# A graph and expert network on one core: node distances as one product of 67 rows, and the routing's steps in the graph stage put elsewhere

## The chip, the cores and the metric

The kernel runs on one core of a Trainium2 chip. The metric is device time in microseconds (us) from start to end of the program. The engines are TensorE (PE, with its weight loads as PEld), VectorE (DVE), ScalarE (ACT), GpSimd (POOL) and SyncE (SP), each with its own instruction stream; they meet through semaphores.

## The reference

64 graphs of 128 nodes with 128 features go through two layers, each of a graph part and a part with 8 experts of which each node takes two. Only the graph part of layer 0 and the routing of its experts are touched. Cut to these:

```python
xc = transpose(layernorm(x))                        # features by nodes
h = relu(bn1(conv1d(xc, conv1_w, pad 0)))
h = bn2(conv1d(h, conv2_w, pad 8))                  # 17 taps
x_conv = transpose(relu(h + xc))
s = x @ w_se.T + b_se                               # 3 numbers for each node
sq = sum(s * s)
dist = sq[:, None] + sq[None, :] - 2 * s @ s.T
A = exp(-dist) * adj
msg = relu(x @ w_msg.T + b_msg)
x_nmp = A @ msg
# gated unit of x_conv, x_nmp and x (r, z, n); x = x + its result
xn = layernorm(x) * gamma + beta
logits = xn @ Wr + br                               # top 2 of 8, softmax over the two
```

## The kernel before

The graph stage (layer0, first block) works on 16 groups of four graphs: a tile is 128 partitions by 512 columns (`W`). Each engine has a function `step(g, par)`, written out by hand, and the order in it is the order on the engine; there is no scheduler. Groups 0 to 3 and the last two are written out, the others run in a loop of two groups. All fp32 products with large weights are three products of rounded halves (`mm3`, L116 to L118: hi by hi, hi by lo, lo by hi).

A step is a pipeline over three groups. For group g TensorE computes conv1 (L601), the product with w_se (L602), the transposed adjacency (L607), a part of the r gate, the messages (L615), the distances (L621 to L623), the 17 taps of the second convolution (L629 to L641), gates z and n of x (L646, L647), then the result of group g-1 is turned back (L228), group g+1 turned in (L590), the neighbours' sum taken (L657), and the rest of the gates (L663 to L669). In between the taps it does the routing of group g-2: behind tap 2 it turns the normalised rows (`rows_in`, L237), behind tap 5 it computes the logits (`route_logits`, L245), behind tap 14 the positions in the experts' lists (`positions`, L254 to L260).

The distances need s on three partitions. ScalarE writes `s3` (L703, Identity with the bias) and `s3sq` (L704, Square), and TensorE adds three products with 3 rows each for each of the four graphs: s by s, -0.5 by s squared, s squared by -0.5 (`half3` holds -0.5). ScalarE takes exp of twice the sum. Before the taps TensorE waits for `h1_hi` (ScalarE, L706) and `h1_lo` (VectorE, L778).

VectorE normalises the rows to be routed (`row_norm`, L326 to L335), for which it waits for `r_rstd` from GpSimd (L1210 to L1216, `row_scale`), finishes the gated unit (L308 needs `dx` from GpSimd, L388; L313), prepares the next group, and then ranks the logits (`order_experts`, `choose`, from L340; `seen`, L360, is what the positions wait for) and computes the slots (`place`, L372 to L382). GpSimd sends the eight quarter-rows of group g-2 to HBM by indirect DMA (`send`, L401), adds the shift to x (`shifted`, L880) and computes the scale for group g-1.

Beside this the stage prepares weights of a later stage: SyncE fetches half a block of `w_1` for each group, ScalarE rounds it (L727, `half_hi`), VectorE takes the rest (L814, `half_lo`), and SyncE, which waits for both two groups later, writes them out (L521 to L526), then fetches the inputs of the group and fills a part of `rows` in HBM with a constant (L545).

Of the kernel before, what the change touches and what calls it, by code (L numbers as in the profile page):

```python
# [23 lines left out]
ALU = mybir.AluOpType  # L24
# [4 lines left out]
GB = 4  # L29
# [23 lines left out]
DOUBLE = 4  # L53

# [105 lines left out]
def layer0(nc, io, x_sb, c):  # L160
    with ExitStack() as ctx:
        def sb(name, shape, dt=F32):
# [43 lines left out]
            xT xc xc_hi xc_lo xcb conv1 h1 h1_hi h1_lo s_out s3 s3sq msg_out msg_pre msg adjT am gates_x dist ex  # L206
# [266 lines left out]
        with ExitStack() as inner:  # L473
# [10 lines left out]
            w_se, b_se = own("w_se", [128, 3]), own("b_se", [3, 1])  # L484
            half3 = own("half3", [3, W])
# [9 lines left out]
            s3, s3sq = own("s3", [3, W]), own("s3sq", [3, W])  # L495
# [87 lines left out]
            def _(t):  # L583
# [11 lines left out]

                def step(g, par):
# [5 lines left out]
                    t.matmul(p_s[0:3, :], w_se[:, :], xc[:, par, :], start=True, stop=True).then_inc(sg["s_out"], 1)  # L602
# [14 lines left out]
                    t.wait_ge(sg["s3"], g + 1)  # L617
                    t.wait_ge(sg["s3sq"], g + 1)
                    for b in range(GB):
                        cols = bass.ts(b, N)  # L620
                        t.matmul(p_dist[:, cols], s3[:, cols], s3[:, cols], start=True, stop=False)  # L621
                        t.matmul(p_dist[:, cols], half3[:, cols], s3sq[:, cols], start=False, stop=False)
                        i = t.matmul(p_dist[:, cols], s3sq[:, cols], half3[:, cols], start=False, stop=True)  # L623
                    i.then_inc(sg["dist"], 1)
# [4 lines left out]
                    for k in range(TAPS):  # L629
                        i = mm3(t, four(p_conv[:, :]), conv2_hi[:, bass.ts(k, D)], conv2_lo[:, bass.ts(k, D)],  # L630
                                h1_hi[:, :, k:k + N], h1_lo[:, :, k:k + N], start=k == 0, stop=k == TAPS - 1)
                        if k == TAPS - 1:
                            i.then_inc(sg["conv2"], 1)
                        if has(g - 2) and k == 2:
                            rows_in(t, g - 2, par)
                        if has(g - 2) and k == 5:
                            route_logits(t, g - 2)
                        if has(g - 2) and k == 14:
                            positions(t, g - 2, par)
                            if isinstance(g, int) and g - 2 == EARLY_R:  # L640
                                counts(t, EARLY_R)  # L641
# [35 lines left out]
            def _(a):  # L677
# [17 lines left out]
                def step(g, par):  # L695
# [6 lines left out]
                    a.wait_ge(sg["s_out"], g + 1)  # L702
                    a.activation(s3[:, :], p_s[0:3, :], ACT.Identity, bias=b_se[:, :]).then_inc(sg["s3"], 1)  # L703
                    a.activation(s3sq[:, :], p_s[0:3, :], ACT.Square, bias=b_se[:, :]).then_inc(sg["s3sq"], 1)  # L704
                    a.wait_ge(sg["h1"], g + 1)
                    a.activation(h1_hi[:, :, PAD:PAD + N], four(h1[:, :]), ACT.Copy).then_inc(sg["h1_hi"], 1)  # L706
                    if has(g - 1):
                        new(a, g - 1)
# [7 lines left out]
                    a.activation(ex[:, :], p_dist[:, :], ACT.Exp, scale=2.0).then_inc(sg["ex"], 1)  # L716
                    if has(g - 2):
# [6 lines left out]
                    a.wait_ge(sg[f"half_in{par}"], parity(g, par, 16) + 16)  # L724
                    if has(g - 2):
                        a.wait_ge(sg[f"half_out{par}"], parity(g, par, 32))
                    a.activation(split_1[:, par, 0, :], raw_1[:, par, :], ACT.Copy).then_inc(sg["half_hi"], 1)  # L727
# [18 lines left out]
            def _(v):  # L746
# [27 lines left out]
                def step(g, par):  # L774
# [38 lines left out]
                    v.wait_ge(sg["half_hi"], g + 1)  # L813
                    v.tensor_tensor(split_1[:, par, 1, :], raw_1[:, par, :], f(split_1[:, par, 0, :]), ALU.subtract).then_inc(sg["half_lo"], 1)  # L814
# [19 lines left out]
                v.memset(seen[:, 0, :], 0.0).then_inc(sg["r_seen"], 1)  # L834
                v.memset(reach[:, 0:1], 0.0)
# [4 lines left out]
                v.memset(half3[:, :], -0.5).then_inc(sg["prep_vec"], 1)  # L840
# [28 lines left out]
            def _(p):  # L869
# [1825 lines left out]

def laid_out(a):
# [20 lines left out]
        "w_se": rows(A[p + "w_se"].T), "b_se": rows(A[p + "b_se"].reshape(3, 1)),  # L2717
# [64 lines left out]
```

## Time and profile before

| | us |
|---|---|
| median of 3 runs | 1815.73 |
| lowest, highest | 1811.65, 1817.96 |
| the profiled execution | 1816.75 |
| its span | 1814.9 |
| PE busy | 1563.9 (86%) |
| DVE busy | 1345.4 (74%) |
| ACT busy | 993.8 (55%) |
| POOL busy | 864.4 (48%) |

The span is that from the first to the last instruction of the profiled execution; a share is busy time over the span. The mean granted TensorE clock is 0.915 of 2.4 GHz. The graph stage takes the first 512 us of the span. The chain of waits on the page follows the last 15% of the span or so and doesn't reach this stage, so the stage is read from timelines and windows.

### The profile page before, as it was taken

The numbers are of one execution on the slowest core, as the hardware profiler recorded it, in microseconds if no ns is written. First come the engines' busy times: TensorE is split into PE (matmuls) and PEld (weight loads), VectorE is DVE, ScalarE is ACT, GpSimd is POOL, SyncE is SP. The second block draws the span as 40 slices with busy tenths as digits, with TensorE's granted clock in tenths as the row PEclk, the third lists the DMA queues.
The fourth block names the chain that finished last, engine by engine and source line by source line (L and its number), as shares of the span: only waits on it lengthen the run. The fifth ranks groups of instructions, "written<-read, shape, count | busy, mean of one in ns | idle before, by whom it ended". The sixth has DMA issues, their size and how long they took to land. (4 is left out here: it accounts for less than half of the span.)

```text
span 1814.9 us, 31895 instructions
## 1 busy us (share of the span) xinstructions
PE 1563.9 (86%) x9012; PEld 1294.3 (71%) x9012; DVE 1345.4 (74%) x3674; ACT 993.8 (55%) x2202; POOL 864.4 (48%) x823
## 2 busy tenths in 40 slices
PE   5899999999959992899999995988888639999970
PEld 3677777777747881788888884877777538888860
DVE  3566767676669983888888875799898528877764
ACT  2333232323237884777777774877677326666650
POOL 1135454545433004766666304488777525555550
PEclk9999999999889995999999996999899569999995
DMA  7865555555238872333333201121112146676638
GB/s 206 248 160 150 121 150 119 148 121 148 58 130 254 289 262 76 64 60 59 58 58 58 48 17 35 27 63 53 50 51 64 35 175 230 229 237 234 237 109 278
DMA packets 143064, 234.52 MB, mean 129 GB/s; under 512 B 21142, under 2 KB 77210, under 8 KB 137830
## 3 DMA queue, kind: packets, MB, share of 16 engines
q1 hardware_dynamic: 113878, 198.21, 37.8%
q0 software_dynamic: 28928, 33.87, 7.7%
q10 hardware_dynamic: 144, 1.11, 0.2%
q8 instruction: 49, 0.80, 0.2%
q14 instruction: 65, 0.53, 0.1%
HBM read 126.62 MB, written 91.53 MB: 120 GB/s over the span
## 5 line engine op out<-in xcount | busy, mean ns | idle before, releaser
L2624 POOL DMA_INDIRECT halves<-f_yr,f_xr x156 | 153.1, 981 | 153.5 <-DVE f_yr L2562 114.8
L1463 ACT ACTIVATE a_probs<-a_scores,a_top 128x128 f32<-128x128 f32 x512 | 163.7, 392 | 77.8 <-DVE a_top L1563 76.2
L401 POOL DMA_INDIRECT rows<-g_row,g_slot_i x128 | 130.8, 1022 | 149.7 <-DVE g_slot_i L381 115.4
L1652 POOL DMA_INDIRECT x_sb<-results,slot_at x104 | 162.1, 1559 | 33.3 <-issue 25.0
L1559 DVE SCALAR_TENSOR_TENSOR a_scores<-a_adj,a_w_edge,a_bank 128x128 f32<-128x128 f32 x512 | 143.1, 341 | 33.7 <-PE a_bank L118 33.5
L2301 POOL DMA_INDIRECT rows<-a_row,a_slot_i x128 | 126.9, 991 | 53.3 <-issue 48.2
L1371 PEld LDWEIGHTS a_bank<-a_v_ones,a_probsT 128*128 128x128 f32 x1024 | 125.3, 193 | 0.1
L1371 PE MATMUL a_bank<-a_v_ones,a_probsT 128*128 128x17 f32 x1024 | 124.4, 254 | 0.0
L116 PE MATMUL g_bank<-g_h_hi,g_conv_hi 128*128 128x512 f32 x272 | 120.9, 444 | 0.0
L116 PE MATMUL a_bank<-a_k_blocks,a_q_hi 128*128 128x512 f32 x192 | 115.6, 602 | 0.0
L117 PE MATMUL g_bank<-g_h_lo,g_conv_hi 128*128 128x512 f32 x272 | 115.0, 423 | 0.0
L118 PE MATMUL g_bank<-g_h_hi,g_conv_lo 128*128 128x512 f32 x272 | 114.2, 420 | 0.0
L2551 DVE TENSOR_TENSOR f_work<-f_work,f_bank 128x512 f32<-128x512 f32 x117 | 80.4, 687 | 38.1 <-PE f_bank L118 38.1
L2513 ACT ACTIVATE f_h_hi<-f_work 128x512 fp32r<-128x512 f32 x117 | 74.0, 632 | 61.5 <-DVE f_work L2551 61.5
L2555 DVE TENSOR_TENSOR f_h_lo<-f_work,f_h_hi 128x512 fp32r<-128x512 f32 x117 | 81.2, 694 | 24.8 <-ACT f_h_hi L2513 18.2
L116 PE MATMUL f_bank<-f_xt_hi,f_wt 128*128 128x512 f32 x234 | 96.1, 411 | 3.1 <-DMA f_wt<-w_dram 3.1
L118 PE MATMUL f_bank<-f_xt_hi,f_wt 128*128 128x512 f32 x234 | 92.2, 394 | 0.0
L117 PE MATMUL f_bank<-f_xt_lo,f_wt 128*128 128x512 f32 x234 | 92.0, 393 | 0.0
L1563 DVE TENSOR_REDUCE a_top<-a_scores 128x4 f32<-128x512 f32 x128 | 87.8, 686 | 4.4
L2507 ACT ACTIVATE f_work<-f_bank 128x512 f32<-128x512 f32 x117 | 69.9, 598 | 34.8 <-PE f_bank L118 34.8
L1643 POOL DMA_INDIRECT a_fresh<-results,slot_at x24 | 23.5, 977 | 132.1 <-POOLq L95 125.4
L1996 ACT ACTIVATE a_probs<-a_bank,a_top 128x128 f32<-128x128 f32 x256 | 73.6, 385 | 18.6 <-DVE a_top L2190 18.5
(414 smaller groups left out, 4858.1 us busy)
## 6 DMA issues: line engine op xcount, KB each, us to landing
f_wt<-w_dram SPq DMA_DIRECT2D x39, 1152.0 KB, 7.6
rows<-vacant SPq DMA_DIRECT2D x128, 260.0 KB
f_xr<-rows SPq DMA_DIRECT2D x78, 260.0 KB, 4.1
f_wt<-w_dram SPq DMA_DIRECT2D x39, 513.5 KB, 5.0
results<-f_yr SPq DMA_DIRECT2D x39, 256.0 KB, 4.3
w_dram<-g_split SPq DMA_DIRECT2D x32, 288.0 KB, 2.5
a_k_blocks<-a_k_split SPq DMA_DIRECT2D x128, 64.0 KB
a_k_blocks<-a_k_split SPq DMA_DIRECT2D x64, 128.0 KB
```

The source lines that it names most:

```text
L116: t.matmul(out, w_hi, x_hi, start=start, stop=False)
L117: t.matmul(out, w_hi, x_lo, start=False, stop=False)
L118: return t.matmul(out, w_lo, x_hi, start=False, stop=stop)
L401: p.indirect_dma_start(rows, bass.IndirectOffsetOnAxis(ap=slot_i[:, par, k, b:b + 1], axis=0), row[:, par, b, k, :], None).then_inc(sent[p ...
L1371: i = t.matmul(p_o[b // 2][:, o:o + HD + 1], probsT[:, u % 2, bass.ts(h, N)], v_ones[:, par, b, head * VH // H, :], start=True, stop=True)
L1463: i = a.activation(probs[:, u % 2, bass.ts(h, N)], src[:, bass.ts(h, N)], ACT.Exp, bias=top[:, u % 2, h:h + 1])
L1559: i = v.scalar_tensor_tensor(scores[:, u % 2, bass.ts(h, N)], adj[:, par, b, :], w_edge[:, head:head + 1], p_s[u % 2][:, bass.ts(h, N)], A ...
L1563: v.tensor_reduce(top[:, u % 2, :], four(src[:, :]), AX.X, ALU.max, negate=True).then_inc(sg["top"], 1)
L1652: p.indirect_dma_start(x_sb[:, GB * g + b, :], None, io["results0"], bass.IndirectOffsetOnAxis(ap=c["slot_at"][:, at:at + 1], axis=0), com ...
L2301: p.indirect_dma_start(rows, bass.IndirectOffsetOnAxis(ap=slot_i[:, par, k, b:b + 1], axis=0), row[:, par, b, k, :], None).then_inc(sent[p ...
L2555: v.tensor_tensor(h_lo[:, u % HR, :], h[:, u % 4, :], f(h_hi[:, u % HR, :]), ALU.subtract).then_inc(sg["h_lo"], 1)
L2624: p.indirect_dma_start(halves, bass.IndirectOffsetOnAxis(ap=tile_row(n, b, D + 1, D + 2).bitcast(U32), axis=0), yr[:, n % YR, b, :], None, ...
```

## The change

The three values of s are computed three times, into partitions 0, 32 and 64: `w_se` has 67 columns with zeros between (`thrice`), and so has the bias. ScalarE writes them into `s_pair`, 67 partitions by two halves by 512. The first half holds s in rows 0 to 2, s squared in rows 32 to 34, and -0.5 in rows 64 to 66; the second half holds s, -0.5 and s squared. The rest is zero, set once. The distances are then one product for each graph, with 67 rows.

The distances stand behind tap 1, `rows_in` behind tap 5 (before: 2), the logits behind tap 8 (5), the positions behind tap 15 (14). ScalarE writes `h1_hi` before s, and the rounded half weights behind `ex`. VectorE takes the rest of the half weights before it ranks the logits. GpSimd computes the scale of the routed rows behind six of the eight sends, and shifts x behind all eight.

```diff
+SQ_A, SQ_B, SK = 32, 64, 67
...
+            w_se, b_se = own("w_se", [128, SK]), own("b_se", [SK, 1])
...
+            s_pair = own("s_pair", [SK, 2, W])
...
+                def distances(g):
+                    t.wait_ge(sg["s3"], g + 1)
+                    t.wait_ge(sg["s3sq"], rise(g, 1, 2))
+                    if not has(g - 1):
+                        t.wait_ge(sg["prep_vec"], 1)
+                    for b in range(GB):
+                        i = t.matmul(p_dist[:, bass.ts(b, N)], s_pair[:, 0, bass.ts(b, N)], s_pair[:, 1, bass.ts(b, N)],
+                                     start=True, stop=True)
+                    i.then_inc(sg["dist"], 1)
...
-                    t.matmul(p_s[0:3, :], w_se[:, :], xc[:, par, :], start=True, stop=True).then_inc(sg["s_out"], 1)
+                    t.matmul(p_s[0:SK, :], w_se[:, :], xc[:, par, :], start=True, stop=True).then_inc(sg["s_out"], 1)
...
-                    t.wait_ge(sg["s3"], g + 1)
-                    t.wait_ge(sg["s3sq"], g + 1)
-                    for b in range(GB):
-                        cols = bass.ts(b, N)
-                        t.matmul(p_dist[:, cols], s3[:, cols], s3[:, cols], start=True, stop=False)
-                        t.matmul(p_dist[:, cols], half3[:, cols], s3sq[:, cols], start=False, stop=False)
-                        i = t.matmul(p_dist[:, cols], s3sq[:, cols], half3[:, cols], start=False, stop=True)
-                    i.then_inc(sg["dist"], 1)
...
+                        if k == 1:
+                            distances(g)
-                        if has(g - 2) and k == 2:
+                        if has(g - 2) and k == 5:
                             rows_in(t, g - 2, par)
-                        if has(g - 2) and k == 5:
+                        if has(g - 2) and k == 8:
                             route_logits(t, g - 2)
-                        if has(g - 2) and k == 14:
+                        if has(g - 2) and k == 15:
                             positions(t, g - 2, par)
...
-                    a.wait_ge(sg["s_out"], g + 1)
-                    a.activation(s3[:, :], p_s[0:3, :], ACT.Identity, bias=b_se[:, :]).then_inc(sg["s3"], 1)
-                    a.activation(s3sq[:, :], p_s[0:3, :], ACT.Square, bias=b_se[:, :]).then_inc(sg["s3sq"], 1)
                     a.wait_ge(sg["h1"], g + 1)
                     a.activation(h1_hi[:, :, PAD:PAD + N], four(h1[:, :]), ACT.Copy).then_inc(sg["h1_hi"], 1)
...
+                    a.wait_ge(sg["s_out"], g + 1)
+                    a.activation(s_pair[0:3, :, :], p_s[0:3, :].unsqueeze(1).to_broadcast([3, 2, W]), ACT.Identity,
+                                 bias=b_se[0:3, :]).then_inc(sg["s3"], 1)
+                    a.activation(s_pair[SQ_A:SQ_A + 3, 0, :], p_s[SQ_A:SQ_A + 3, :], ACT.Square, bias=b_se[SQ_A:SQ_A + 3, :]).then_inc(sg["s3sq"], 1)
+                    a.activation(s_pair[SQ_B:SQ_B + 3, 1, :], p_s[SQ_B:SQ_B + 3, :], ACT.Square, bias=b_se[SQ_B:SQ_B + 3, :]).then_inc(sg["s3sq"], 1)
...
                     if has(g + 1):
                         front_norm(g + 1)
+                    v.wait_ge(sg["half_hi"], g + 1)
+                    v.tensor_tensor(split_1[:, par, 1, :], raw_1[:, par, :], f(split_1[:, par, 0, :]), ALU.subtract).then_inc(sg["half_lo"], 1)
...
                     if has(g - 2) and g < NG - 1:
-                        send(p, g - 2, par)
+                        send(p, g - 2, par, 0, 6)
+                    if has(g - 1):
+                        row_scale(p, g - 1)
+                    if has(g - 2) and g < NG - 1:
+                        send(p, g - 2, par, 6, 8)
                     if has(g + 1):
                         shifted(g + 1, 1 - par)
-                    if has(g - 1):
-                        row_scale(p, g - 1)
```

TensorE in the loop over groups, from the message product on, before (the line numbers of the changed kernel are some 10 higher, so L116 there is L117):

```order
L615 MATMUL g_bank<-g_w_msg,g_xc 128x128 x4
L621 MATMUL g_bank<-g_s 128x128
L622 MATMUL g_bank<-g_s3sq,g_half 128x128
L623 MATMUL g_bank<-g_half,g_s3sq 128x128
L621 MATMUL g_bank<-g_s 128x128
```

The same place of the changed kernel:

```order
L625 MATMUL g_bank<-g_w_msg,g_xc 128x128 x4
L117 MATMUL g_bank<-g_h_hi,g_conv_hi 128x512
L118 MATMUL g_bank<-g_h_lo,g_conv_hi 128x512
L119 MATMUL g_bank<-g_h_hi,g_conv_lo 128x512
L117 MATMUL g_bank<-g_h_hi,g_conv_hi 128x512
L118 MATMUL g_bank<-g_h_lo,g_conv_hi 128x512
L119 MATMUL g_bank<-g_h_hi,g_conv_lo 128x512
L598 ISA
L602 MATMUL g_bank<-g_s_pair 128x128 x4
```

The three products for each graph, twelve in all, have become one for each graph, and two taps (three products each) stand in front of them.

ScalarE in the same loop, from the evacuation of conv1 (`g_h`) to the gate's tanh, before; `g_split` is the half weights:

```order
L701 ACTIVATE g_h<-g_bank,g_affine 128x512
L703 ACTIVATE g_s<-g_bank,g_b_se 3x512
L704 ACTIVATE g_s3sq<-g_bank,g_b_se 3x512
L706 ACTIVATE g_h_hi<-g_h 128x4x128
L275 ACTIVATE g_nn<-g_pre_n,cols 128x512
L712 ACTIVATE g_msg<-g_msg_pre 128x512
L716 ACTIVATE g_ex<-g_bank 128x512
L281 ACTIVATE g_r_xc<-g_bank 128x512
L287 ACTIVATE g_row<-g_row 128x4x128
L293 ACTIVATE g_tanh_gap<-g_gap 128x4
L294 ACTIVATE g_tanh_gap<-g_gap 128x4
L727 ACTIVATE g_split<-g_raw 128x576
```

And now:

```order
L705 ACTIVATE g_h<-g_bank,g_affine 128x512
L707 ACTIVATE g_h_hi<-g_h 128x4x128
L711 ACTIVATE g_s_pair<-g_bank,g_b_se 3x1024
L713 ACTIVATE g_s_pair<-g_bank,g_b_se 3x512
L714 ACTIVATE g_s_pair<-g_bank,g_b_se 3x512
L276 ACTIVATE g_nn<-g_pre_n,cols 128x512
L720 ACTIVATE g_msg<-g_msg_pre 128x512
L724 ACTIVATE g_ex<-g_bank 128x512
L728 ACTIVATE g_split<-g_raw 128x576
L282 ACTIVATE g_r_xc<-g_bank 128x512
L288 ACTIVATE g_row<-g_row 128x4x128
```

`g_h_hi` moved ahead of the s values, which are three instructions and not two, and `g_split` ahead of the routing.

GpSimd from one group to the next, before:

```order
L401 DMA rows<-g_row,g_slot_i 69632x130 x8
L880 TENSOR_TENSOR g_xcb<-g_xc,g_affine 128x512
L1210 TENSOR_TENSOR g_r_rstd<-g_r_mv,ln_eps 128x4
L1212 TENSOR_TENSOR g_r_rstd<-g_r_rstd,ln_eps 128x4
L1214 TENSOR_TENSOR g_r_rstd<-g_r_rstd,g_r_mv 128x4
L1216 TENSOR_TENSOR g_r_rstd<-g_r_rstd,minus_half 128x8
L388 TENSOR_TENSOR g_dx<-g_xc,g_nn 128x512
```

And now:

```order
L402 DMA rows<-g_row,g_slot_i 69632x130 x6
L1223 TENSOR_TENSOR g_r_rstd<-g_r_mv,ln_eps 128x4
L1225 TENSOR_TENSOR g_r_rstd<-g_r_rstd,ln_eps 128x4
L1227 TENSOR_TENSOR g_r_rstd<-g_r_rstd,g_r_mv 128x4
L1229 TENSOR_TENSOR g_r_rstd<-g_r_rstd,minus_half 128x8
L402 DMA rows<-g_row,g_slot_i 69632x130 x2
L891 TENSOR_TENSOR g_xcb<-g_xc,g_affine 128x512
L389 TENSOR_TENSOR g_dx<-g_xc,g_nn 128x512
```

The scale `g_r_rstd` moved ahead of the last two sends and of `g_xcb`; `g_dx` is last in both.

## Rows read from the trace of the kernel before

**Rows 1.** Windows of two groups and fourteen: span, busy of each engine (instructions), PEclk, DMA, GB/s.
```profile
269.18:299.00 29.82, 28.25 (x155) 22.42 (x154) 20.91 (x63) 9.70 (x19) 14.50 (x17) 1.00 0.55 137
299.00:330.48 31.48, 31.09 (x155) 24.89 (x154) 21.12 (x63) 9.53 (x19) 14.39 (x17) 0.89 0.52 129
89.32:512.60 423.28, 410.52 (x2137) 326.34 (x2136) 292.25 (x869) 132.95 (x250) 191.83 (x214) 0.95 0.51 129
```

**Rows 2.** Timeline of TensorE in one group: start, length, line, operation, idle before it.
```profile
269.18 1.02 PE L602 MATMUL g_bank<-g_xc,g_w_se 128*3 128x512 f32 x2
...
271.32 1.05 PE L615 MATMUL g_bank<-g_w_msg,g_xc 128*128 128x128 f32 x8
272.30 0.48 PE L621 MATMUL g_bank<-g_s 3*128 3x128 f32 x2
...
275.17 0.50 PE L116 MATMUL g_bank<-g_h_hi,g_conv_hi 128*128 128x512 f32 x1
...
278.76 0.65 PE L237 MATMUL g_bank<-ident,g_row 128*128 128x128 f32 x4 [1.19 <-DVE g_row L335]
...
288.65 0.19 PE L254 MATMUL g_bank<-g_mask,before 128*128 128x32 bf16 x1
...
299.00 1.02 PE L602 MATMUL g_bank<-g_xc,g_w_se 128*3 128x512 f32 x2
```

**Rows 3.** Table of waits, TensorE, 29 to 507 us: total, times, longest.
```profile
PE g_bank L116 <- DVE g_cv_lo L824: 10.7, 15, 4.2
PE g_bank L237 <- DVE g_row L335: 7.1, 7, 1.3
```

**Rows 4.** Windows at and behind the distances of the group at 178.80.
```profile
182.00:185.00 3.00, 3.00 (x25) 2.88 (x26) 1.37 (x3) 1.13 (x3) 2.84 (x4) 0.98 0.88 208
185.00:188.00 3.00, 3.00 (x8) 2.32 (x9) 2.93 (x6) 0.50 (x1) 0.85 (x1) 0.50 0.91 189
```

**Rows 5.** Timeline of ScalarE in the group of rows 2.
```profile
269.84 0.78 ACT L701 ACTIVATE g_h<-g_bank,g_affine 128x512 f32<-128x512 f32 x1
270.50 0.66 ACT L703 ACTIVATE g_s<-g_bank,g_b_se 3x512 f32<-3x512 f32 x1
...
271.64 0.61 ACT L706 ACTIVATE g_h_hi<-g_h 128x512 fp32r<-128x512 f32 x1
```

**Rows 6.** Timeline of ScalarE ahead of the first group.
```profile
20.90 2.02 ACT L740 ACTIVATE g_conv_hi<-g_conv_raw 128x2176 fp32r<-128x2176 f32 x1
```

**Rows 7.** Timeline of VectorE in the group of rows 2.
```profile
272.29 0.69 DVE L778 TENSOR_TENSOR g_h_lo<-g_h,g_h_hi 128x512 fp32r<-128x512 f32 x1 [1.40 <-ACT g_h_hi L706]
...
275.31 1.87 DVE L326 TENSOR_SCALAR g_row<-x_sb,g_r_mv,g_r_rstd 128x128 f32 x4 [1.73 <-POOL g_r_rstd L1216]
...
278.55 0.68 DVE L308 SCALAR_TENSOR_TENSOR g_dx<-g_tz,g_dx 128x512 f32<-128x512 f32 x1
...
286.94 0.16 DVE L360 TENSOR_TENSOR seen<-seen,g_mask_sum 128x8 bf16<-128x8 bf16 x1
...
289.50 0.17 DVE L381 CAST g_slot_i<-g_slot_now 128x8 uint32<-128x8 f32 x1
```

**Rows 8.** Timeline of GpSimd, from the first send of rows 2's group on.
```profile
290.46 1.03 POOL L401 DMA_INDIRECT rows<-g_row,g_slot_i  x1 [7.51 <-DVE g_slot_i L381]
...
299.38 1.35 POOL L401 DMA_INDIRECT rows<-g_row,g_slot_i  x1 [0.30 <-issue]
...
304.78 1.26 POOL L388 TENSOR_TENSOR g_dx<-g_xc,g_nn 128x512 f32<-128x512 f32 x1
```

**Rows 9.** Timeline of VectorE at the end of the second group.
```profile
80.03 0.17 DVE L769 COPY g_split<-g_raw 128x3 f32<-128x3 f32 x1 [1.46 <-DMA g_raw<-in_w]
...
81.31 0.75 DVE L814 TENSOR_TENSOR g_split<-g_raw,g_split 128x576 fp32r<-128x576 f32 x1
81.98 0.74 DVE L817 SCALAR_TENSOR_TENSOR g_cv<-g_bank,g_affine,g_xcb 128x512 f32<-128x512 f32 x1
```

**Rows 10.** Costliest groups of instructions on the page: count, busy, mean ns, idle before.
```profile
L1652 POOL DMA_INDIRECT x_sb<-results,slot_at x104 | 162.1, 1559 | 33.3 <-issue 25.0
```

More of the change, by code:

```diff
@@ L205, in layer0 @@
             r_gate r_twin raw0 raw1 w_hi w_lo w_tail stored0 stored1 half_in0 half_in1 half_hi half_lo half_out0 half_out1 weights conv2_in conv2_head input prep_pool prep_vec split stats pairs squared mean_var var_eps rstd xn
-            xT xc xc_hi xc_lo xcb conv1 h1 h1_hi h1_lo s_out s3 s3sq msg_out msg_pre msg adjT am gates_x dist ex
+            xT xc xc_hi xc_lo xcb conv1 h1 h1_hi h1_lo s_zero s_out s3 s3sq msg_out msg_pre msg adjT am gates_x dist ex
             conv2 cv cv_hi cv_lo nmp nmp_hi nmp_lo gates tr tz hn rn pre_n nn dx zx upd upT added
@@ L483, in layer0 @@
             w_msg, b_msg = own("w_msg", [128, D]), own("b_msg", [128, D])
-            w_se, b_se = own("w_se", [128, 3]), own("b_se", [3, 1])
-            half3 = own("half3", [3, W])
+            w_se, b_se = own("w_se", [128, SK]), own("b_se", [SK, 1])
             tmp = own("tmp", [128, 2])
@@ L494, in layer0 @@
             h1_lo = own("h1_lo", [128, GB, N + 2 * PAD], F32R)
-            s3, s3sq = own("s3", [3, W]), own("s3sq", [3, W])
+            s_pair = own("s_pair", [SK, 2, W])
             ex, am = own("ex", [128, W]), own("am", [128, W])
@@ L701, in step @@
                     a.activation(h1[:, :], p_conv[:, :], ACT.Relu, bias=bn1_shift, scale=bn1_scale).then_inc(sg["h1"], 1)
-                    a.wait_ge(sg["s_out"], g + 1)
-                    a.activation(s3[:, :], p_s[0:3, :], ACT.Identity, bias=b_se[:, :]).then_inc(sg["s3"], 1)
-                    a.activation(s3sq[:, :], p_s[0:3, :], ACT.Square, bias=b_se[:, :]).then_inc(sg["s3sq"], 1)
                     a.wait_ge(sg["h1"], g + 1)
                     a.activation(h1_hi[:, :, PAD:PAD + N], four(h1[:, :]), ACT.Copy).then_inc(sg["h1_hi"], 1)
+                    if not has(g - 1):
+                        a.wait_ge(sg["prep_vec"], 1)
+                    a.wait_ge(sg["s_out"], g + 1)
[3 more added lines that the diff above has]
+                    a.activation(s_pair[SQ_B:SQ_B + 3, 1, :], p_s[SQ_B:SQ_B + 3, :], ACT.Square, bias=b_se[SQ_B:SQ_B + 3, :]).then_inc(sg["s3sq"], 1)
                     if has(g - 1):
@@ L716, in step @@
                     a.activation(ex[:, :], p_dist[:, :], ACT.Exp, scale=2.0).then_inc(sg["ex"], 1)
+                    a.wait_ge(sg[f"half_in{par}"], parity(g, par, 16) + 16)
+                    if has(g - 2):
+                        a.wait_ge(sg[f"half_out{par}"], parity(g, par, 32))
+                    a.activation(split_1[:, par, 0, :], raw_1[:, par, :], ACT.Copy).then_inc(sg["half_hi"], 1)
                     if has(g - 2):
@@ L723, in step @@
                             weight_head(e)
[L724 to L727, printed above, removed]
                     a.wait_ge(sg["cv"], g + 1)
@@ L812, in step @@
                             weight_rest(e)
-                    v.wait_ge(sg["half_hi"], g + 1)
-                    v.tensor_tensor(split_1[:, par, 1, :], raw_1[:, par, :], f(split_1[:, par, 0, :]), ALU.subtract).then_inc(sg["half_lo"], 1)
                     v.wait_ge(sg["conv2"], g + 1)
@@ L834, in _ @@
                 v.memset(seen[:, 0, :], 0.0).then_inc(sg["r_seen"], 1)
+                v.memset(s_pair[:, :, :], 0.0).then_inc(sg["s_zero"], 1)
                 v.memset(reach[:, 0:1], 0.0)
@@ L839, in _ @@
                 v.memset(h1_lo[:, :, :].bitcast(F32), 0.0)
-                v.memset(half3[:, :], -0.5).then_inc(sg["prep_vec"], 1)
+                v.wait_ge(sg["s_zero"], 1)
+                v.memset(s_pair[SQ_B:SQ_B + 3, 0, :], -0.5)
+                v.memset(s_pair[SQ_A:SQ_A + 3, 1, :], -0.5).then_inc(sg["prep_vec"], 1)
                 v.wait_ge(sg["prep_pool"], 2)
@@ L2693, in program, with thrice @@
         layer1_ffn(nc, io, x_sb, x2_sb, c)
+def thrice(m):
+    out = np.zeros((SK, m.shape[1]), np.float32)
+    for at in (0, SQ_A, SQ_B):
+        out[at:at + 3] = m
+    return out
 def laid_out(a):
@@ L2716, in laid_out @@
         "w_msg": rows(A[p + "w_msg"].T), "b_msg": rows(np.broadcast_to(A[p + "b_msg"], (128, D))),
-        "w_se": rows(A[p + "w_se"].T), "b_se": rows(A[p + "b_se"].reshape(3, 1)),
+        "w_se": rows(thrice(A[p + "w_se"]).T), "b_se": rows(thrice(A[p + "b_se"].reshape(3, 1))),
     }
```

## The prediction

> **What bounds the kernel now.** Three views were read, in this order. First the windows of the graph stage. It has 16 groups; I let a group begin where its product with w_se starts on TensorE. A group without a fall of the clock lasts 29.82 us, one with a long fall 31.48 us, and the last fourteen together, from 89.32 to the last gate product, 423.28 us, at a mean granted clock of 0.95 [rows 1]. TensorE is busy in 28.25 of 29.82 us and 410.5 of 423.3 us; VectorE in 20.9 of 29.82, ScalarE in 9.7, GpSimd in 14.5. So the stage is TensorE's.
>
> Second, TensorE's timeline of one clean group [rows 2]: message product from 271.32, the twelve distance products (L621 to L623) from 272.30 until the taps of the second convolution begin at 275.17, the turned routed rows (L237) at 278.76 behind a wait of 1.19, positions (L254) at 288.65, next group at 299.00. The table of waits has just two for TensorE in this stage: 7.1 us for g_row in 7 groups, and 10.7 us for g_cv_lo, 0.39 in an ordinary group [rows 3].
>
> Third, the clock around the distances [rows 4]. In the group that starts at 178.80 TensorE is busy without a gap in 182 to 185, with the three-row products, and in 185 to 188 the grant is 0.50, the level of 1.2 GHz. In the clean group the grant stays 1.00 throughout [rows 1]. There are nine such falls in the last fourteen groups, and each begins in or just behind the distances (rows of the one at 185 stand for all); no other part of a group is followed by one. 5% of 423.3 us is 21 us of TensorE's work lost.
>
> **The change, part by part.**
>
> *Distances.* Gone are twelve products with 3 rows, 275.17 - 272.30 = 2.87 us a group [rows 2]. Added are four fp32 products of 128x128. The row nearest to them is the message product: also four of fp32 128x128, 272.30 - 271.32 = 0.98 us; I add 0.09 for the return to the taps: 1.07. Bounds: 0.90 (four at the pitch of the old ones, 2.87 / 12 = 0.24) and 1.3. Saved: 1.80 us a group.
>
> *What they wait for.* ScalarE now writes h_hi first: g_h ends at 270.62, so h_hi, which started at 271.64, runs from about 270.66 to 271.3 [rows 5]; h_lo on VectorE, 0.69 us, is ready at 272.0 instead of 272.98 [rows 7]. TensorE is there at 272.3: 0.3 us to spare. With the old order the taps would wait 0.7 us, so this move is needed for the first gain. Then come one Identity over 1024 columns and two Squares. From 512 columns in 0.61 to 2176 in 2.02 us a column costs 0.85 ns [rows 5, 6]; so 0.66 + 0.44 = 1.1 us, and two at a pitch of 0.57: done at about 273.5. TensorE has done two taps (0.735 each) by 272.35 + 1.47 = 273.8. 0.3 us to spare again; lower bound nothing, upper bound 0.5 us a group if the broadcast from PSUM is slower. I take nothing. The wider w_se (67 columns) streams the same 512 columns: nothing.
>
> *Routed rows.* L326 waited 1.73 us for g_r_rstd and started at 275.31 [rows 7]. GpSimd now makes it behind six sends, not behind eight and g_xcb: the first send is at 290.46, the pitch (299.38 - 290.46) / 7 = 1.27 [rows 8], so six end 7.6 later and the scale 3.0 behind that. With the positions one tap later this is 2.9 us into the next group. VectorE gets to L326 at about 3.9 (behind the message sum), and rows are ready by 7.3 at the latest. TensorE gets to them behind six taps and the distances, 3.17 + 4.4 + 1.07 = 8.6. The 1.19 is gone, with 1.3 us of cover.
>
> *TensorE's own loop* is then 29.82 - 1.80 - 1.19 = 26.83 us. The 0.39 for g_cv_lo stays: its chain behind the last tap is untouched.
>
> *What is late next.* A second loop, which had slack, closes at nearly the same length. GpSimd: first send to the end of g_dx, 304.78 + 1.26 - 290.46 = 15.58 [rows 8], and 0.3 for interrupting the sends once more: 15.9. Now g_dx is late for VectorE (8.2 us into the group, VectorE is there at 7.3; before, it was there at 9.37 and g_dx ended at 7.15). VectorE from L308 to the end of `seen`: 278.55 to 287.10, 8.55 us, and 0.7 for half_lo, now in front of the routing: 9.25 [rows 7]. Positions to the slots: 289.50 - 288.65 = 0.85; slots to the first send: 0.96; two hand-overs 0.1. Sum 27.06. I take a group of 27.1 us; range 26.7 to 27.8.
>
> *Half weights earlier.* ScalarE's part comes behind g_ex, where it sits idle; VectorE's 0.75 us is in the loop above and no longer in front of g_cv. SyncE waits for half_lo, so the fill of `rows` with 8 transfers starts some 6 us earlier in a group. The DMA engines are busy for 0.55 of a group [rows 1], 0.6 in a shorter one; nothing in the stage waits for inputs.
>
> *The clock.* A fall follows the three-row products, and these go; what is left in front of the taps (w_se, transposes, message, 2.4 us with 0.7 of dense products among them) never brought one alone. I take no falls. At full clock fourteen groups of before would be 14 x 29.82 - 0.8 = 416.7, so the falls show as only 6.6 of the 21 us: most of the rest hid in the wait for g_row, which is now gone too.
>
> The rule on this in the Trainium skill, TensorE: Matmul & The Clock Gate, section "Part 1: The HAM clock gate", speaks against me: it halves the clock after the engine was idle and restores it once busy. By it a stretch without a gap brings no fall whatever its products, so swapping the products would take none away (a result like that of the first rival below). This trace does not agree: TensorE has no gap in 182 to 185.
>
> *First two groups.* They end with g_cv behind the last raw weights: landed 80.03, g_cv 81.98, half_lo 0.67 of it between [rows 9]. The landing doesn't move; only that 0.7 is gained, once.
>
> **The sum.** From 89.32 on: 423.2 - (14 x 27.1 - 0.8) = 423.2 - 378.6 = 44.6; with 0.7, 45.3 us. The profiled execution took 1816.75 (span 1814.9): 1771.4. It stands 1.0 above the median of the runs, 1815.73, so **1771 us**.
>
> **Rivals.**
>
> *The falls stay.* If it is not the three rows but the whole stretch ahead of the taps that lowers the clock, or if the denser program gets its own falls, the same 21 us stay and nothing hides them: 1771 + 21 = 1792. Against: clean groups have the same stretch and keep 1.00 [rows 1]. For: only five of fourteen groups are clean.
>
> *The second loop is longer.* Sends at 1.1 instead of 0.96 while the fill runs (the first one takes 1.03), or an Identity late by 0.5: 1 us a group, 1785.
>
> *Slower than before.* The sends now lie on the loop, and the fill starts earlier, beside more of them. An indirect transfer of another stage takes 1559 ns each [rows 10]. If L401's became that slow, 8 x 0.6 = 4.8 us a group, 31.9, and 1771 + 67 = 1838. It decides from 44.6 / 14 / 8 = 0.40 us more a send, 1.36. Against: today's sends already run beside the fill, at 0.96.
>
> *It doesn't do what it says.* The stage ends 45 us sooner, and the next one waits for a transfer instead: 1816. Against: that stage's first rows come after a common stop of all engines.
>
> **How the numbers follow.** Forecast 60%, own range 1764 to 1782 (a group of 26.7 to 27.8). Falls stay 15%, 1792. Longer loop 16%, 1785. Better than 1764: 4%. Slower 3%. No effect 2%. The range 1763 to 1793 leaves out the last three and a little of the second. A difference counts from 0.3% (5.4 us), about what a measurement of this kernel can tell from none: faster 0.94, same 0.02, slower 0.04.
>
> **What would show it.** Groups of about 27.1 us from the third on; granted clock 1.00 in all windows of them; 1 us of distances between taps 2 and 3; no TensorE wait at L238; a new VectorE wait of about 1 us for g_dx, and one of TensorE of 0.2 for `seen` or the mask. I am wrong if the clock falls in the groups again, if TensorE waits for g_s_pair, or if the sends lengthen.

## The result, and the profile after

| us | before | after |
|---|---|---|
| median of 4 runs | 1816.83 | 1771.53 |
| lowest, highest | 1811.65, 1817.96 | 1766.23, 1773.65 |
| the profiled execution | 1816.75 | 1770.79 |
| its span | 1814.9 | 1768.9 |

The changed kernel is faster: the ratio is 0.9752, with a 95% interval from 0.9723 to 0.9781. The forecast was 1771 us, and the profiled execution took 1770.79. The sum agrees better than its terms: two of them were wrong by some 5 us each, in opposite directions. That they cancel is luck.

Busy time over the whole span, from the page of the changed kernel:

```profile
PE 1506.9 (85%) x8756; PEld 1248.8 (71%) x8756; DVE 1338.9 (76%) x3676; ACT 1015.2 (57%) x2218; POOL 864.0 (49%) x823
```

TensorE is busy for 57 us less. Windows of the changed kernel (columns as in [rows 1]): two groups, all groups from the third to the start of the last, and the end of the second group:

```profile
254.83:281.90 27.07, 26.14 (x138) 20.76 (x137) 20.13 (x63) 11.04 (x20) 14.45 (x17) 1.00 0.58 150
281.90:309.00 27.10, 26.13 (x139) 20.83 (x138) 20.17 (x63) 10.89 (x20) 14.16 (x17) 1.00 0.60 150
93.52:444.72 351.20, 340.08 (x1783) 270.45 (x1782) 264.71 (x808) 142.44 (x248) 181.04 (x201) 1.00 0.60 151
84.00:92.00 8.00, 5.88 (x15) 4.66 (x16) 4.61 (x15) 2.09 (x4) 2.11 (x4) 0.57 0.94 319
```

Against [rows 1]: a group lasts 27.1 us in place of 29.82, or 31.48 with a long fall, and the granted clock is 1.00 in every one of these groups. But the third group starts at 93.52, not at 89.32 as before. The last row is why: the clock is at 0.57 there.

TensorE in the group that starts at 227.75, to be laid beside [rows 2]:

```profile
227.75 1.02 PE L612 MATMUL g_bank<-g_xc,g_w_se 128*67 128x512 f32 x2
...
229.76 1.05 PE L625 MATMUL g_bank<-g_w_msg,g_xc 128*128 128x128 f32 x8
...
232.33 1.16 PE L602 MATMUL g_bank<-g_s_pair 67*128 67x128 f32 x8
...
233.24 0.48 PE L117 MATMUL g_bank<-g_h_hi,g_conv_hi 128*128 128x512 f32 x1
...
236.16 0.60 PE L238 MATMUL g_bank<-ident,g_row 128*128 128x128 f32 x4
...
245.31 0.19 PE L255 MATMUL g_bank<-g_mask,before 128*128 128x32 bf16 x1 [0.58 <-DVE g_mask L351]
```

The distances take 233.24 - 232.33 = 0.91 us. The turned rows (L238) wait for nothing; the positions (L255) wait 0.58 for the mask, in eleven groups, where 0.2 was foreseen. The table of waits, TensorE from 29 to 480 us and VectorE's longest one from 93 to 446 us, says how often (compare [rows 3]):

```profile
PE g_bank L117 <- DVE g_cv_lo L832: 21.7, 16, 10.4
PE g_bank L255 <- DVE g_mask L351: 6.0, 11, 0.6
PE g_bank L407 <- DVE seen L361: 0.2, 1, 0.2
...
DVE g_dx L309 <- POOL g_dx L389: 27.0, 11, 2.5
```

Why the mask is late stands in the timelines of ScalarE, GpSimd and VectorE in the same group (compare [rows 5, 7, 8]):

```profile
229.24 0.63 ACT L707 ACTIVATE g_h_hi<-g_h 128x512 fp32r<-128x512 f32 x1
229.77 1.09 ACT L711 ACTIVATE g_s_pair<-g_bank,g_b_se 3x1024 f32<-3x1024 f32 x1
...
231.59 0.68 ACT L714 ACTIVATE g_s_pair<-g_bank,g_b_se 3x512 f32<-3x512 f32 x1
...
231.33 1.03 POOL L402 DMA_INDIRECT rows<-g_row,g_slot_i  x1 [0.20 <-DMA rows<-vacant]
232.67 1.45 POOL L402 DMA_INDIRECT rows<-g_row,g_slot_i  x1 [0.30 <-issue]
...
235.15 1.29 POOL L389 TENSOR_TENSOR g_dx<-g_xc,g_nn 128x512 f32<-128x512 f32 x1
...
247.99 1.03 POOL L402 DMA_INDIRECT rows<-g_row,g_slot_i  x1 [7.10 <-DVE g_slot_i L382]
...
236.47 0.69 DVE L309 SCALAR_TENSOR_TENSOR g_dx<-g_tz,g_dx 128x512 f32<-128x512 f32 x1 [2.45 <-POOL g_dx L389]
...
242.01 0.75 DVE L807 TENSOR_TENSOR g_split<-g_raw,g_split 128x576 fp32r<-128x576 f32 x1
...
245.06 0.18 DVE L351 TENSOR_SCALAR g_mask<-g_rank 128x32 bf16<-128x32 f32 x1
245.55 0.16 DVE L361 TENSOR_TENSOR seen<-seen,g_mask_sum 128x8 bf16<-128x8 bf16 x1
...
247.04 0.17 DVE L382 CAST g_slot_i<-g_slot_now 128x8 uint32<-128x8 f32 x1
```

This is the second loop: first send (247.99), eight sends, shift, `g_dx` 15.53 us later (236.44 + 27.08 - 247.99), L309, the ranking, the slots, and 11.52 us after L309's start the next first send. Nothing in it waits except for itself: 15.53 + 0.03 + 11.52 = 27.08.

The end of the second group, VectorE and then TensorE, which is new against [rows 9]:

```profile
67.42 0.69 DVE L309 SCALAR_TENSOR_TENSOR g_dx<-g_tz,g_dx 128x512 f32<-128x512 f32 x1 [2.90 <-POOL g_dx L389]
...
73.62 0.17 DVE L777 COPY g_split<-g_raw 128x3 f32<-128x3 f32 x1
...
82.50 0.17 DVE L777 COPY g_split<-g_raw 128x3 f32<-128x3 f32 x1 [2.10 <-DMA g_raw<-in_w]
...
86.12 0.76 PE L117 MATMUL g_bank<-g_cv_hi,g_small_hi 128*128 128x512 f32 x1 [5.84 <-DVE g_cv_lo L832]
```

The last raw weight is there at 82.50, before at 80.03. TensorE waits 5.84 us for it, and then works at 0.50 until the clock comes back.

**Where the 46.0 us of span come from.** Starts of the third and the last group, the last product of the last group's positions, and what lies behind it, whose code is the same in all the kernels:

| us | third group | last group | last positions | from there to the end |
|---|---|---|---|---|
| before | 89.32 | 481.24 | 554.48 | 1260.4 |
| after | 93.52 | 444.72 | 513.55 | 1255.4 |
| change | 4.20 later | 36.52 earlier | 40.93 earlier | 5.0 shorter |

Thirteen groups gave 391.92 - 351.20 = 40.7, the last group with its routing 4.4, the first two took back 4.2, and the rest of the kernel is 5.0 shorter. Windows of this rest, before and after:

```profile
554.53:1814.90 1260.37, 1067.76 (x6489) 901.27 (x6486) 984.79 (x2617) 816.67 (x1882) 642.21 (x567) 0.91 0.42 121
513.60:1768.90 1255.30, 1062.82 (x6489) 896.68 (x6486) 983.34 (x2617) 816.32 (x1882) 642.69 (x566) 0.91 0.42 122
```

TensorE has the same 6489 products in both, is idle for 192.6 and 192.5 us, and busy for 4.9 us less.

### The profile page after: what moved, and what is told of

It reads as the page before. It is cut to its first block and busy times, and to the rows that moved or that the text cites. A ratio compares the mean times of both kernels' runs of the same rounds, so it can differ in the third digit from the quotient of the medians.

```text
span 1768.9 us, 31429 instructions
## 1 busy us (share of the span) xinstructions
PE 1506.9 (85%) x8756; PEld 1248.8 (71%) x8756; DVE 1338.9 (76%) x3676; ACT 1015.2 (57%) x2218; POOL 864.0 (49%) x823
## 5 line engine op out<-in xcount | busy, mean ns | idle before, releaser
L402 POOL DMA_INDIRECT rows<-g_row,g_slot_i x128 | 134.6, 1052 | 137.0 <-DVE g_slot_i L382 96.7
L117 PE MATMUL a_bank<-a_k_blocks,a_q_hi 128*128 128x512 f32 x192 | 115.0, 599 | 0.0
L117 PE MATMUL g_bank<-g_h_hi,g_conv_hi 128*128 128x512 f32 x272 | 114.2, 420 | 0.1
L118 PE MATMUL g_bank<-g_h_lo,g_conv_hi 128*128 128x512 f32 x272 | 108.3, 398 | 0.0
L119 PE MATMUL g_bank<-g_h_hi,g_conv_lo 128*128 128x512 f32 x272 | 108.1, 397 | 0.0
L117 PE MATMUL f_bank<-f_xt_hi,f_wt 128*128 128x512 f32 x234 | 95.8, 409 | 4.0 <-DMA f_wt<-w_dram 4.0
```

The source lines that it names most:

```text
L117: t.matmul(out, w_hi, x_hi, start=start, stop=False)
L118: t.matmul(out, w_hi, x_lo, start=False, stop=False)
L119: return t.matmul(out, w_lo, x_hi, start=False, stop=stop)
L402: p.indirect_dma_start(rows, bass.IndirectOffsetOnAxis(ap=slot_i[:, par, k, b:b + 1], axis=0), row[:, par, b, k, :], None).then_inc(sent[p ...
```

## The experiments

Each changes one or two things in the changed kernel. Where no ratio is given, the time is one profiled execution, and the kernel before took 1808.9 to 1815.3 beside them (medians). The groups of the stage, not the total, decide these.

**Twelve three-row products, at the new place.**

```diff
                     for b in range(GB):
-                        i = t.matmul(p_dist[:, bass.ts(b, N)], s_pair[:, 0, bass.ts(b, N)], s_pair[:, 1, bass.ts(b, N)],
-                                     start=True, stop=True)
+                        cols = bass.ts(b, N)
+                        t.matmul(p_dist[:, cols], s3[:, cols], s3[:, cols], start=True, stop=False)
+                        t.matmul(p_dist[:, cols], half3[:, cols], s3sq[:, cols], start=False, stop=False)
+                        i = t.matmul(p_dist[:, cols], s3sq[:, cols], half3[:, cols], start=False, stop=True)
```

> The changed kernel, but the distances are again twelve products with three rows (s, s squared and -0.5 in tiles of their own), at the new place behind tap 1. Theory A (the three-row products lower the clock): the falls come back in most groups from the third on; a clean group lasts 27.1 + 1.6 = 28.7 us, one with a fall 1.7 us more for each 3.4 us at the lower level, and the kernel takes about 1808 to 1815. Rival (the whole low stretch in front of the taps did it, and it is now broken up): granted clock 1.00 in all groups, 28.7 us each, 1793.

1797.35 us. Its windows: a clean group, one with a fall, and three stretches at and behind the distances of the second of them (twelve products, 211.93 to 214.7):

```profile
178.96:207.27 28.31, 27.92 (x154) 22.68 (x153) 22.32 (x63) 9.62 (x19) 14.59 (x17) 1.00 0.52 134
207.27:237.19 29.92, 29.51 (x154) 23.72 (x153) 22.44 (x63) 9.71 (x19) 14.62 (x17) 0.94 0.59 148
210.00:213.00 3.00, 2.98 (x18) 2.24 (x18) 2.77 (x8) 1.73 (x4) 2.48 (x4) 1.00 0.72 153
213.00:216.00 3.00, 3.00 (x22) 2.69 (x22) 3.00 (x2) 1.09 (x2) 2.22 (x2) 0.99 0.07 22
216.00:219.00 3.00, 3.00 (x9) 2.31 (x8) 2.86 (x13) 0.07 (x1) 0.20 (x1) 0.50 0.00 0
```

The falls are back, in seven of the thirteen groups from the third to the start of the last (before: eight), with TensorE busy throughout. The falls decide for theory A, but not the size: a clean group needs 28.3 and not 28.7, and just over half of the groups have a fall, so the time is nearer to the rival's 1793 than to 1808.

**The same twelve at the old place**, ahead of the taps (same edit, and `distances(g)` in front of the wait for `h1_hi`).

> The changed kernel with twelve three-row products at their old place in front of the taps; all the other moves of the change are in it. Theory A (rows, not place: three-row products lower the clock): falls in at least half of the groups as in the run with them behind tap 1, 28.3 us a clean group and 29.9 with a fall, 1797. Rival (the place adds to it: more low stretch in one piece): long falls too, 30 us and more in such a group, over 1803.

1807.64 us, which is in the rival's range (over 1803), and so are the 30.1 us of a group with a fall. Clean groups need 28.5; nine of thirteen groups have a fall, against seven in the kernel above. What is added is a wait of 0.4 us a group:

```profile
PE g_bank L604 <- ACT g_s3sq L712: 4.9, 13, 0.4
```

Thirteen groups take 386.1 us here and 380.4 at the new place. So the place adds this wait and perhaps two of the nine falls; at the new place the three-row products bring falls too.

**Twelve products again, but with 67 rows.**

```diff
-                        i = t.matmul(p_dist[:, bass.ts(b, N)], s_pair[:, 0, bass.ts(b, N)], s_pair[:, 1, bass.ts(b, N)],
-                                     start=True, stop=True)
+                        for _ in range(3):
+                            i = t.matmul(p_dist[:, bass.ts(b, N)], s_pair[:, 0, bass.ts(b, N)],
+                                         s_pair[:, 1, bass.ts(b, N)], start=True, stop=True)
```

> The changed kernel with each of the four 67-row products of the distances made three times in a row, so twelve products behind tap 1 again, as many and as long as the three-row ones, but with 67 rows; s_pair and its evacuation unchanged. Theory A: it is the few rows of the old products that lower the clock, not the length of the stretch without 512-column products. Then no falls from the third group on, all groups alike at 28.1 to 28.3 us (26.35 and 1.8), TensorE's clock 1.00: 1771 + 13 x 1.1 = 1785 us. Rival: the stretch of twelve small products lowers the clock whatever their rows. Then falls in about every other group, clean groups of 28.3 us and groups with a fall of 29.9 us, clock 0.96, as with the twelve three-row products at the same place: 1797 us.

1790.79 us. TensorE alone, three stretches at the same place of a group (busy, clock, DMA, GB/s):

```profile
237.00:240.00 3.00, 3.00 (x19) 1.00 0.63 135
240.00:243.00 3.00, 3.00 (x23) 1.00 0.07 22
243.00:246.00 3.00, 3.00 (x17) 1.00 0.00 0
```

and all groups:

```profile
93.67:459.58 365.91, 361.15 (x1992) 293.94 (x1991) 289.00 (x808) 142.47 (x248) 183.17 (x201) 1.00 0.57 145
```

This settles the clock for this place. Number and place of the products are those of the first experiment, and the twelve take 2.7 us against 2.9; their rows differ, and not one of the thirteen groups has a fall (365.91 / 13 = 28.15 us each). Two things differ with the rows and were not tried apart: the three-row products of a graph are added up, and their values aren't mostly zeros. Adding up alone is an unlikely cause, since the taps do it too, at 1.00. The total is 6 above the 1785 expected: the groups account for 0.4 of it, and the part behind the stage, 1260.7 here and 1255.4 in the changed kernel, for 5.3.

**The 67-row product alone**, in the kernel before: distances at the old place, all orders as before.

> The kernel before with only the distances changed: one product of 67 rows a graph, at the old place in front of the taps; all orders as before. Theory A (before, a loop held a clean group at 29.8 us: slots, eight sends, shift, scale, row norm, the wait of TensorE at the turned rows, twelve taps, positions): groups stay at 29.8 us, the wait at the turned rows grows from 1.2 to about 3 us, no falls, about 1805. Rival (each product less shortens the group): 28.0 us a group and 1780.

1803.39 us; groups of 28.9 to 29.5, and TensorE busy for only 26.30 of 29.27 in a clean one. All thirteen groups, and TensorE's waits from 93 to 474 us:

```profile
93.70:473.62 379.92, 347.54 (x1784) 275.38 (x1783) 268.81 (x808) 142.26 (x248) 175.76 (x202) 0.98 0.55 140
PE g_bank L238 <- DVE g_row L336: 12.1, 10, 1.5
PE g_bank L602 <- ACT g_s_pair L711: 11.6, 13, 0.9
PE g_bank L117 <- DVE g_cv_lo L831: 4.7, 13, 0.4
PE g_bank L117 <- DVE g_h_lo L785: 3.9, 13, 0.3
```

TensorE's work shrinks, and the group doesn't follow: it is held by the loop of GpSimd and VectorE, through the turned rows at tap 2 and the positions 12 taps behind them. The expectation had the time right to 2 us and not its parts: the wait at the turned rows is at most 1.5 us and not 3, there is one of 0.9 for `g_s_pair`, and four of the thirteen groups have a fall where none was expected. These falls begin 5.6 to 6.3 us into a group, where those of the kernel before began (5.4 to 7.5), and no three-row product is left. So the rows aren't the only thing that brings falls at the old place.

The other moves are what turns shorter work into time. Thirteen groups took 391.9 us before. The product alone makes them 379.9, the moves alone (the first experiment) 380.4, and both together 351.2: 12.0 and 11.5 us apart, 40.7 together.

**GpSimd in its old order**, all else changed.

```diff
-                        send(p, g - 2, par, 0, 6)
-                    if has(g - 1):
-                        row_scale(p, g - 1)
-                    if has(g - 2) and g < NG - 1:
-                        send(p, g - 2, par, 6, 8)
+                        send(p, g - 2, par)
                     if has(g + 1):
                         shifted(g + 1, 1 - par)
+                    if has(g - 1):
+                        row_scale(p, g - 1)
```

> The changed kernel with GpSimd's old order: all eight sends, then the shift, then the scale. Theory A: the scale comes 6.5 us into the group and not 2.9, the rows are ready at about 9.5 and TensorE is at them at 8.6; it waits about 1 us again, a group lasts 28.0 to 28.3 us and the kernel 1783 to 1787. Rival (three taps more are cover enough): 27.1 and 1771.

1800.46 us, 13 more than expected. The wait is there, but it is 1.8 us a group and not 1, and it brings falls that no expectation had. The wait's row, TensorE's wait in one group, and TensorE's windows around it:

```profile
PE g_bank L238 <- DVE g_row L336: 22.0, 12, 2.3
...
158.58 1.11 PE L238 MATMUL g_bank<-ident,g_row 128*128 128x128 f32 x4 [2.34 <-DVE g_row L336]
...
153.00:156.00 3.00, 3.00 (x16) 1.00 0.49 105
156.00:159.00 3.00, 0.66 (x4) 0.94 0.00 0
159.00:162.00 3.00, 3.00 (x10) 0.50 0.03 8
```

Seven groups have a wait of 2.2 to 2.3 us, and five of them a fall at it; where the wait is 1.7 us or less there is none. Groups with a fall need 30.4 us, the two with the same wait and no fall 29.0 to 29.1, the others mostly 28.45. So a fall costs some 1.3 us here.

**The last two sends behind `g_dx` of the next step.**

```diff
                         gru_diff(p, g - 1, 1 - par)
+                    if has(g - 3):
+                        send(p, g - 3, 1 - par, 6, 8)
...
-                    if has(g - 2) and g < NG - 1:
-                        send(p, g - 2, par, 6, 8)
```

> The changed kernel with the last two sends of a group behind g_dx of the next one on GpSimd. Theory A (the loop over the sends, g_dx, VectorE and the mask holds the group at 27.08): VectorE's wait for g_dx goes, TensorE's wait for the mask (0.5 us) goes, a group lasts 26.5 us and the kernel 1764. Rival (the mask is late for VectorE's own work, not for g_dx): 27.08 stays, 1771.

1762.61 us. Groups of 26.3 to 26.4, and TensorE's only wait from 93 us on is

```profile
PE g_bank L117 <- DVE g_cv_lo L832: 4.7, 13, 0.4
```

So the wait for the mask came from the second loop, and TensorE's own loop is 342.60 / 13 = 26.35 us long.

**The half weights back behind the routing**, on ScalarE and VectorE.

```diff
                         front_norm(g + 1)
-                    v.wait_ge(sg["half_hi"], g + 1)
-                    v.tensor_tensor(split_1[:, par, 1, :], raw_1[:, par, :], f(split_1[:, par, 0, :]), ALU.subtract).then_inc(sg["half_lo"], 1)
...
                             weight_rest(e)
+                    v.wait_ge(sg["half_hi"], g + 1)
+                    v.tensor_tensor(split_1[:, par, 1, :], raw_1[:, par, :], f(split_1[:, par, 0, :]), ALU.subtract).then_inc(sg["half_lo"], 1)
```

> The changed kernel with the half weights back where they were on ScalarE and VectorE, behind the routing. Theory A (on VectorE the rest is either in the loop over g_dx and the mask or, behind the slots, in front of g_cv; one costs what the other gives): a group stays at 27.1 us within 0.2, the mask is no longer late, TensorE waits longer for g_cv_lo instead (1.0 instead of 0.4), 1769 to 1772. Rival (the shorter loop pays): 26.5 us and 1763.

1761.7 us; groups of 26.4 to 26.7, no wait for the mask. My theory fell: I had the group at 27.1 either way. VectorE's `g_split` leaves the second loop and lands in front of `g_cv`, where VectorE had the time: TensorE's wait for `g_cv_lo` adds up to 5.3 us in 13 groups, where 0.39 a group would be 5.1. So moving the half weights forward cost 27.1 - 26.6 = 0.5 us a group. Why a group needs 0.2 more here than with the late sends stays open.

**Both together.**

> The changed kernel with two edits together: the half weights back behind the routing on ScalarE and VectorE, and the last two sends of a group behind g_dx of the next step on GpSimd. Each alone gave groups of 26.3 to 26.7 us (1762.6 and 1761.7 us in one run). Theory A: both take away the same wait for the mask, and what then holds a group is TensorE's own loop (busy time and 0.39 for g_cv_lo); so together they give no more than one alone: groups of 26.35 us, 1760 to 1762 us. Rival: each hides a part of its own, and the gains add: groups of 25.9 or less, 1755 us.

1761.08 us median of 4 runs (1758.44 to 1765.77), ratio 0.9728 (0.9686 to 0.977). A group and the whole stretch:

```profile
249.71:276.10 26.39, 25.98 (x138) 20.76 (x137) 21.23 (x63) 11.04 (x20) 15.08 (x17) 1.00 0.62 153
91.68:434.21 342.53, 337.75 (x1783) 270.34 (x1782) 275.18 (x808) 142.48 (x248) 188.99 (x202) 1.00 0.62 155
```

Theory A: with the late sends in place, the half weights give nothing more, since both took the same wait away. TensorE is idle for 0.41 of 26.39.

**Raw weights fetched ahead of the fills**, in the changed kernel. SyncE's step is cut into the inputs (`load`) and the fill, and `raw_in` fetches one raw weight:

```diff
+                raw_in(0)
+                raw_in(1)
+                load(1, 1)
+                fill(0)
+                put_weights(0)
+                raw_in(2)
...
+                put_weights(3)
+                raw_in(5)
+                fill(1)
```

> The changed kernel with another order on SyncE in the first groups: the raw expert weights are fetched ahead of the fills of rows. Theory A (the first two groups wait for raw weights behind the fills and then pay for the clock that fell in the wait): the third group starts at 78 to 83 us instead of 93.5, TensorE's waits of 10.4 and 5.8 us for g_cv_lo go, 1756 to 1760. Rival (the volume on the DMA engines bounds these groups, whatever the order): the third group starts at 90 or later and the kernel takes 1768.

1778.54 us: slower than the changed kernel, and neither theory had it; the rival only had the start right. The third group starts at 91.09, 2.4 earlier, but then lasts 37.0 us: VectorE's statistics for the fourth group stand in front of the ranking, and its inputs now came behind the fills (a wait of 9.2 us on VectorE, and of 8.26 for the mask on TensorE). **With the late sends besides:**

> The last two sends behind g_dx, and the raw expert weights ahead of the fills. If the two are independent: 1762.6 - 13 = 1750, groups of 26.4 us, ratio to the kernel before 0.963. If the fills that are put off collide with the sends of the first routed groups: groups 3 to 5 longer than 26.4 and 1755 to 1760.

1768.88 us median (1766.15 to 1769.31), ratio 0.9747 (0.9713 to 0.978): later groups of 26.35 as expected, and the third again 35.69, with a wait of 7.84. Both expectations (1750, and 1755 to 1760) were too low, since they took over a gain of the early fetch that isn't there.

**The start in another order.** The kernel with both edits; raw weights 0 and 1 are fetched and split ahead of the first group, 2 to 5 in the first, 6 and 7 in the second, and the fourth group's inputs come ahead of the third fill.

```diff
+                load(0, 0)
+                raw_in(0)
+                raw_in(1)
...
+                load(1, 1)
+                fill(0)
+                for e in range(6):
+                    put_weights(e)
+                    raw_in(e + 2)
+                load(2, 0)
+                fill(1)
+                put_weights(6)
+                put_weights(7)
+                load(3, 1)
+                fill(2)
```

> The kernel of the last expectation (both edits), with the start in another order besides: the raw convolution weights of taps 0 and 1 are fetched and split ahead of the first group, 2 to 5 in the first group, 6 and 7 in the second, each fetch ahead of the stage's fills, and the inputs of the fourth group ahead of the third fill. Theory A: the first two groups wait for the landing and splitting of these weights, and pay for the clock behind such a wait; with the weights early the third group starts at 78 to 84 us in place of 93, later groups stay at 26.35 us: 1746 to 1752 us. Rival: the bytes of the first two groups and of the fills set the start whatever their order, so the third group starts at 90 or later, or what it gains is lost in the third: 1759 to 1765 us. Earlier, with the raw weights ahead of the fills alone, 3 us were lost rather than gained, in a wait of 8 us of the third group for inputs that came behind the fills.

1749.70 us median (1745.88 to 1753.61), ratio 0.9656 (0.9613 to 0.9699): the best version. In the same series of runs it is 11.4 us under the kernel with the two edits, and its ratio is 1% under that of the changed kernel. The third group starts at 81.50, and the clock stays at 1.00 from there to the start of the last group:

```profile
PE g_bank L117 <- DVE g_cv_lo L851: 9.7, 15, 4.8
...
81.50:424.07 342.57, 337.80 (x1784) 270.47 (x1782) 274.99 (x808) 142.49 (x248) 190.40 (x203) 1.00 0.65 161
```

Against the kernel with the two edits, the wait at the end of the second group is down from 5.21 to 0.27 us, that of the first from 9.24 to 4.8. This confirms that the first two groups wait for the raw weights. The clock is a part of the price: the second group is 31.15 - 24.69 = 6.5 us shorter, which is 1.5 more than its wait shrank, and its granted clock is 1.00 in place of 0.95.

## Why the prediction was right, step by step

- **Distances.** Forecast 1.07 us, measured 0.91: saved 1.96 and not 1.80. Twelve 67-row products in place of four cost 28.15 - 26.35 = 1.80 a group.
- **What they wait for.** Right: no wait for `g_s_pair` or `h_lo` from the third group on. With the distances in front of the taps and the old order there are both, 0.9 and 0.3 us.
- **Turned rows.** Right: the 1.19 is gone. GpSimd's move of the scale carries it: without the move TensorE waits up to 2.3 us.
- **TensorE's own loop.** Forecast 26.83, measured 26.35. 0.16 of this are the distances; the product with w_se takes 0.1 less, and the rest is spread over steps that differ by 0.1 or less.
- **The second loop.** Forecast 27.06, measured 27.08, out of terms that cancel: first send to `g_dx` 15.53 (15.9 forecast), L309 to the end of `seen` 9.24 (9.25), and from there to the first send 2.28 (1.91; positions to slots is 1.73 here, not 0.85). VectorE's wait for `g_dx` is 2.5 us, not 1: VectorE is there at 6.3, not 7.3, and `g_dx` ends at 8.7, not 8.2. I had put half_lo into this loop and so paid 0.7 a group for it; the step I left out is that behind the routing it costs nothing.
- **The clock.** Right: no falls, and for the new place the experiments with twelve products of 3 and of 67 rows show why. The prediction gave the rows as the whole cause; the 67-row product at the old place still had four falls in thirteen groups, so the first rival was right in part, and the moves count too. The rule weighed in the prediction, that the clock halves after idle time (the Trainium skill, TensorE: Matmul & The Clock Gate, "Part 1: The HAM clock gate"), fits one kind of fall here: the wait of 2.34 us, with 0.50 behind it. The trace does not agree with it on the other kind, behind busy three-row products. The prediction put the time by that rule at about 1792.
- **First two groups.** Wrong, the step that failed: "The landing doesn't move; only that 0.7 is gained, once." Counted from 0, raw weight 6 goes into the buffer of weight 4, and is fetched only when VectorE has split that, which it begins at 73.62 and not at 71.64, since it waits for `g_dx` first (2.90 us) and does half_lo. So the last landing moved by 2.5 us, `g_cv` by 1.8, and the wait of 5.84 put the clock down for the gates: `g_cv` to next group 9.75 us, not 7.34. 4.2 lost where 0.7 was to be gained. That the waits cost clock is borne out by the other start (above). What moved the landing is read from this one trace and not shown: with the half weights back behind the routing the third group still starts at 93.00, with the 67-row product alone and all orders as before at 93.70, and with the three-row products and the new orders at 89.54. I had used the clock rule only against the change's aim, not on the waits that I left in place.
- **Thirteen groups and the last one.** Forecast 391.9 - 13 x 27.1 = 39.6, and 5.0 for the last; measured 40.7 (the fourth and fifth are 26.3 and 26.7) and 4.4.
- **Behind the stage.** Forecast nothing, measured 5.0 less. In the eleven kernels of the experiments, with the same code there, it is 1252.8 to 1260.7. So 5.0 is within this spread, and I don't count it as a gain of the change. TensorE's records there say where it is: busy for 4.9 us less at the same number of products and the same idle time, with 219.9 us of this part at 0.50 against 234.0 before. So the clock fell for less long; why stays open. Without it the profiled execution would have taken 1775.8, still in the range of 1764 to 1782.
- **Rivals.** Falls stay: no, in this kernel. The second loop longer: it is the bound, as forecast, but not longer. Slower sends: no, most take 0.96 as before; one of the last two takes 1.45, and the last took 1.35 before [rows 8]. No effect: the stage's gain of 40.9 reached the end in full.

## What to carry over

Ask of each edit which loop it lies on: here the shorter product alone moved a clean group by half a microsecond, since another engine's loop was nearly as long, and moving a piece of work forward cost time in a loop that had no slack, although its engine was idle a moment later. When a stage has a ramp at its start, follow its buffers: what an engine frees late lands late, and the wait of 5.84 us cost 2.4 us more, since TensorE came out of it at half its clock. Gather products of few rows into one with many, if they come in a row: it saves their time, and here, with the other moves, it saved the clock as well.

## What was not expected of the hardware

- Behind two taps and twelve products of 128x128 with 3 rows TensorE's clock fell to 0.50 without any gap, in 7 groups of 13; behind twelve with 67 rows, most of them zero, in 0 of 13.
- With GpSimd's old order waits of 2.2 to 2.3 us brought a fall in five of seven groups; those of 0.6 us and less in the changed kernel brought none from the third group on. With the 67-row product alone four of thirteen groups fell, each behind two waits of 0.8 to 0.9 and 0.3 us; the other nine have the same waits and no fall, and what the waits have to do with it was not tried by itself.
- 67 rows cost TensorE no more than 3: four products take 0.91 us, 0.23 each, and the twelve of before 2.87, 0.24 each.
- Evacuating from PSUM to three partitions takes 1.09 us for 1024 columns and 0.68 for 512. That is no less than for 128 partitions, where 512 columns take 0.60 us (L282) to 0.78 (L701, [rows 5]).
